# Four PSUM banks in one ring, shared by the row-maximum pass and the batch's small jobs, in an attention kernel

**Profile.** One profiled execution on the slowest core, in us unless ns is written; L12 is line 12 of the kernel. 1 busy time (PEld: TensorE's weight loads), 2 busy tenths in 40 slices (PEclk: granted clock), 3 DMA queues, 4 the chain that ended last, 5 costly groups with the idle time before them and its releaser, 6 DMA issues.

```text
span 1246.9 us, 23552 instructions
## 1 busy us (share of the span) xinstructions
PE 1146.2 (92%) x7461; PEld 498.5 (40%) x7461; DVE 1012.1 (81%) x3194; ACT 914.6 (73%) x2134; POOL 421.1 (34%) x631
## 2 busy tenths in 40 slices
PE   5499989999999999999999999999999999988664
PEld 2123433444344434543354434543454335334442
DVE  5588778888888888888888887888888888953898
ACT  4147767788777877687778777787768776876797
POOL 2013432235223521443223522352244321223586
PEclk9569999999999999999999999999999999999665
DMA  3732460305130343006120603033300611000123
GB/s 109 160 52 69 149 128 9 45 2 104 39 53 2 65 78 53 2 14 129 27 28 2 115 28 51 2 68 75 53 2 16 127 30 25 2 2 1 34 102 135
DMA packets 45818, 68.23 MB, mean 55 GB/s; under 512 B 10240, under 2 KB 27392, under 8 KB 45696
## 3 DMA queue, kind: packets, MB, share of 16 engines
q1 hardware_dynamic: 45696, 66.74, 26.1%
HBM read 41.81 MB, written 24.12 MB: 53 GB/s over the span
## 4 chain that ended last, share of the span: by engine, by line
PE 73%; POOL 6%; issue 6%; DVE 5%; DMA 4%; ACT 3%; SPq 2%; POOLq 0%; ACTq 0%; DVEq 0%
PE ps_o L585 21%; PE ps_t L567 19%; PE ps_m L553 18%; PE ps_j L536 4%; PE ps_j L508 3%; POOL qkv L1206 3%; PE ps_j L523 2%; ACT prob L754 2%; PE ps_j L503 2%; DMA scratch<-parts 2%; DMA qst<-max_rows 1%; DVE masked L937 1%; PE ps_j L530 1%; PE ps_j L497 1%; POOL z_rstd L1156 1%
## 5 line engine op out<-in xcount | busy, mean ns | idle before, releaser
L754 ACT ACTIVATE prob<-ps_t 128x512 f32<-128x512 f32 (+3 forms) x1536 | 686.9, 496 | 246.1 <-PE ps_t L567 242.0
L937 DVE CUSTOM_DVE_ANT_0 masked<-ps_m,causal 128x128 bf16<-128x128 f32 (+3 forms) x1024 | 446.9, 486 | 77.2 <-PE ps_m L553 70.3
L567 PE MATMUL ps_t<-qst,kst 99*128 99x512 bf16 (+3 forms) x1536 | 480.0, 330 | 8.4 <-DMA qst<-max_rows 6.5
L553 PE MATMUL ps_m<-kst,qst 96*128 96x512 bf16 (+3 forms) x1536 | 453.4, 336 | 23.8 <-DMA qst<-scratch 18.4
L941 DVE TENSOR_REDUCE maxes<-ps_m 128x1 f32<-128x512 f32 x512 | 331.6, 685 | 54.5 <-PE ps_m L553 49.6
L1171 POOL TENSOR_SCALAR_AFFINE_SELECT prob<-prob 128x512 f32<-128x512 f32 x256 | 163.1, 637 | 583.6 <-ACT prob L754 583.6
L585 PE MATMUL ps_o<-prob,vst 128*32 128x512 f32 (+3 forms) x3072 | 328.6, 500 | 4.0 <-ACT o_sb L763 2.7
L553 PEld LDWEIGHTS ps_m<-kst,qst 96*128 96x128 bf16 x1536 | 140.4, 98 | 285.2 <-DVE maxes L937 92.8
L567 PEld LDWEIGHTS ps_t<-qst,kst 99*128 99x128 bf16 x1536 | 147.8, 98 | 185.4 <-ACT prob L754 109.2
L585 PEld LDWEIGHTS ps_o<-prob,vst 128*32 128x32 f32 x3072 | 61.5, 108 | 130.9 <-issue 84.8
L937 DVE DVE_READ_ACCUMULATOR2_ANT maxes<- 128x1 f32 x1024 | 84.9, 83 | 0.0
(11 more groups left out here) (133 smaller groups left out, 891.4 us busy)
## 6 DMA issues: line engine op xcount, KB each, us to landing
qst<-scratch SPq DMA_DIRECT2D x192, 128.0 KB, 5.6
scratch<-parts SPq DMA_DIRECT2D x15, 768.0 KB, 5.8
rows<-in_L_attn_x_dram SPq DMA_DIRECT2D x8, 1024.0 KB, 8.5
kst<-scratch SPq DMA_DIRECT2D x48, 128.0 KB, 4.3
out_dram<-prob SPq DMA_DIRECT2D x8, 512.0 KB, 2.9
scratch<-parts SPq DMA_DIRECT2D x10, 384.0 KB, 4.0
out_dram<-s_sb SPq DMA_DIRECT2D x4, 512.0 KB, 2.9
out_dram<-resid SPq DMA_DIRECT2D x4, 512.0 KB, 2.9
```

What stands on the lines that cost most here:

```text
L553: last = pe.matmul(ps_m[:, g, n * length:(n + 1) * length], qst[u // 2][0:KROWS, NKV * (u % 2) + j, qt * P:(qt + 1) * P], kst[par][0:KROWS ...
L567: pe.matmul(ps_t[:, i % RING, q0:CHUNK], kst[par][:, head, kt * P:(kt + 1) * P], qst[u // 2][:, NKV * (u % 2) + head, c * CHUNK + q0:(c + ...
L754: act.activation(prob[:, n % 3, head, q0:CHUNK], ps_t[:, i % RING, q0:CHUNK], ACT.Exp, scale=DH ** -0.5).then_inc(exped, 1)
L937: last = dve.tensor_tensor_reduce(masked[:, i % 2, m * length:(m + 1) * length], view[:, m, :], causal[:, CHUNK - length:CHUNK], 1.0, NEG, ...
```

**Starting point.**

- time, median of 3 runs: 1248.49 us (1245.96 to 1254.57)
- profiled execution: its own time, its span: 1249.05 us, 1246.9 us
- TensorE clock granted, mean of the span: 0.951
- PE busy: 1146.2 us (92%)
- DVE busy: 1012.1 us (81%)
- ACT busy: 914.6 us (73%)
- POOL busy: 421.1 us (34%)

**Reference program.**

```python
xn = x * rsqrt(mean(x * x) + eps) * norm_w
q, k, v = heads(xn @ w_q) * rope, heads(xn @ w_k) * rope, heads(xn @ w_v)
scores = where(causal, q @ k.T / 4, -inf)
s = softmax(scores) @ v                  # the softmax takes the true row maximum
x = layernorm(x + (x + s @ w_o))
x8 = clip(round(x / x_scale), -128, 127) # x_scale from the largest |x| of the whole tensor
x = layernorm(x + (x8 @ w8.T) * x_scale * w_scale.T + bias)
```

**Change tried.** All PE writes that went to `ps_m` or `ps_j` within the batches are listed in PE's order (`job_ring`), and an entry's place modulo 4 is its bank. Before it writes an entry, PE waits until the entry four places earlier has been read, whichever engine reads it. Before, a maximum bank waited for the maximum bank three earlier, and a job for the job before it. The readers take the same bank. One wait is added on DVE, in the job `out`, for its own last such job. The number of PSUM banks (8) stays, as do the instructions that compute, and their order on each engine.

```diff
+JRING = 4
+def job_ring():
+    entries = []
+    for i in range(NMB + FIRST_LEAD):
+        entries.append(("bank", 0, i))
+        if i == NMB + 3:
+            entries.append(("max", 0, 0))
+    for b in range(NB):
+        jobs = jobs_of(b, b == 0, b == NB - 1)
+        for n in range(STEPS):
+            for slot in banks_at(n, b == 0):
+                for i in slot:
+                    over, i = divmod(i, UNITS * NMB)
+                    if b + over < NB:
+                        entries.append(("bank", b + over, i))
+            if n in jobs:
+                kind, i, of, _ = jobs[n]
+                entries.append((kind, of, i))
+    entries.append(("out", NB - 1, 2 * UNITS - 1))
+    return entries
...
-        ps_m = ctx.enter_context(nc.psum_tensor("ps_m", [P, RING, CHUNK], F32))
+        ps_m = ctx.enter_context(nc.psum_tensor("ps_m", [P, JRING, CHUNK], F32))
-        ps_j = ctx.enter_context(nc.psum_tensor("ps_j", [P, CHUNK], F32))
+        def ring_bank(kind, b, i):
+            return ps_m[:, PLACE[kind, b, i] % JRING]
...
+            def wait_place(kind, b, i):
+                at = PLACE[kind, b, i] - JRING
+                if at >= 0:
+                    kind, b, i = ENTRIES[at]
+                    if kind == "bank":
+                        pe.wait_ge(bank_read, b * UNITS * NMB + i + 1)
+                    else:
+                        wait_read(pe, kind, i, b)
...
-                g = i % RING
-                if i >= RING or not (isinstance(b, int) and b == 0):
-                    pe.wait_ge(bank_read, b * UNITS * NMB + i - RING + 1)
+                ring = ring_bank("bank", b, i)
+                wait_place("bank", b, i)
...
-                        job(kind, i, of, par ^ other, before)
-                        before = (kind, i, of)
+                        wait_place(kind, of, i)
+                        job(kind, i, of, par ^ other, None, ring_bank(kind, of, i))
...
                     o = bank_.rearrange("p (t j w) -> p t j w", t=4, w=VW)
+                    if b or i:
+                        dve.wait_ge(free["out"], b * 8 + i)
```

More of the change, by code:

```diff
@@ L70 @@
 RING = 3
-assert NMB % RING == 0 and UNIT_STEPS * NKV % RING == 0
+assert UNIT_STEPS * NKV % RING == 0
+JRING = 4
 SLOTS = NKV
@@ L182, in jobs_of @@
     return found
+def job_ring():
[17 more added lines that the diff above has]
+    return entries
+ENTRIES = job_ring()
+PLACE = {entry: at for at, entry in enumerate(ENTRIES)}
 def attention_ffn(nc, x, w_q, w_k, w_v, w_o, norm_w, w8, wscale, bias, rope, out):
@@ L268, in attention_ffn @@
         ps_t = ctx.enter_context(nc.psum_tensor("ps_t", [P, RING, CHUNK], F32))
-        ps_m = ctx.enter_context(nc.psum_tensor("ps_m", [P, RING, CHUNK], F32))
+        ps_m = ctx.enter_context(nc.psum_tensor("ps_m", [P, JRING, CHUNK], F32))
         ps_o = ctx.enter_context(nc.psum_tensor("ps_o", [P, CHUNK], F32))
-        ps_j = ctx.enter_context(nc.psum_tensor("ps_j", [P, CHUNK], F32))
-        ps_j_bf = ps_j[:, :].bitcast(BF16)
         banks_a = [ps_t[:, 0], ps_t[:, 1], ps_t[:, 2], ps_o[:, :]]
-        banks_b = [ps_m[:, 0], ps_m[:, 1], ps_m[:, 2], ps_j[:, :]]
+        banks_b = [ps_m[:, g] for g in range(JRING)]
+        def ring_bank(kind, b, i):
+            return ps_m[:, PLACE[kind, b, i] % JRING]
         def first_bank(n):
@@ L483, in _, with job @@
         def _(pe):
-            def job(kind, i, b, par, before, bank_=ps_j[:, :], tail=False):
+            def wait_place(kind, b, i):
[6 more added lines that the diff above has]
+                        wait_read(pe, kind, i, b)
+            def job(kind, i, b, par, before, bank_, tail=False):
                 if kind == "vT":
@@ L516, in job @@
                     pe.wait_ge(max_chain, (b * UNITS + i) * 4 + 4)
-                    last = pe.transpose(ps_j_bf[0:3 * NKV * TILES, 0:P],
+                    last = pe.transpose(bank_.bitcast(BF16)[0:3 * NKV * TILES, 0:P],
                                         max_parts[:, :, :].rearrange("p s n -> p (s n)"), ident_bf[:, :])
@@ L547, in bank @@
                     pe.wait_ge(q_in[u], b * 96 + 96)
-                g = i % RING
-                if i >= RING or not (isinstance(b, int) and b == 0):
-                    pe.wait_ge(bank_read, b * UNITS * NMB + i - RING + 1)
+                ring = ring_bank("bank", b, i)
+                wait_place("bank", b, i)
                 for n, j in enumerate(heads):
-                    last = pe.matmul(ps_m[:, g, n * length:(n + 1) * length],
+                    last = pe.matmul(ring[:, n * length:(n + 1) * length],
                                      qst[u // 2][0:KROWS, NKV * (u % 2) + j, qt * P:(qt + 1) * P],
@@ L606, in _ @@
                 if i == NMB + 3:
-                    job("max", 0, 0, 0, before)
+                    wait_place("max", 0, 0)
+                    job("max", 0, 0, 0, None, ring_bank("max", 0, 0))
             for head in range(NKV):
@@ L611, in batch @@
             def batch(b, par, prior, first, last):
-                before = ("max", 0, b)
                 jobs = jobs_of(b, first, last)
@@ L638, in _ @@
             b = NB - 1
-            job("out", 7, b, 1, ("wo", 1, b))
+            wait_place("out", b, 7)
+            job("out", 7, b, 1, None, ring_bank("out", b, 7))
             pe.wait_ge(bank_read, NB * UNITS * NMB)
@@ L696, in sumsq_pair, with job @@
                 act.activation(junk[:, t % 2], rows[:, b, t], ACT.Square, accum_out=sumsq[:, t:t + 1]).then_inc(sumsq_done, 1)
-            def job(kind, i, b, par, bank_=ps_j[:, :], tail=False):
+            def job(kind, i, b, par, bank_, tail=False):
                 if kind not in ("xT", "kv", "vT", "max", "sT"):
@@ L719, in job @@
                         act.wait_ge(max_in, (b * UNITS + i) * 48)
-                    act.activation(max_rows[:, :], ps_j_bf[0:3 * NKV * TILES, 0:P], ACT.Copy).then_inc(free["max"], 1)
+                    act.activation(max_rows[:, :], bank_.bitcast(BF16)[0:3 * NKV * TILES, 0:P], ACT.Copy).then_inc(free["max"], 1)
                 elif kind == "sT":
@@ L789, in _ @@
                            ACT.Copy).then_inc(w8T_done, 1)
-            job("max", 0, 0, 0)
+            job("max", 0, 0, 0, ring_bank("max", 0, 0))
             def batch(b, par, prior, first, last):
@@ L806, in batch @@
                             kind, i, of, other = jobs[n - 2]
-                            job(kind, i, of, par ^ other)
+                            job(kind, i, of, par ^ other, ring_bank(kind, of, i))
                         if not last and head in (SIDE_HEAD, 3) and 0 <= n - SUMSQ_STEP < 4:
@@ L877, in _, with job @@
         def _(dve):
-            def job(kind, i, b, par, bank_=ps_j[:, :]):
+            def job(kind, i, b, par, bank_):
                 if kind not in ("kv", "q", "out", "wo"):
@@ L930, in bank @@
                 n = len(heads)
-                view = ps_m[:, g, 0:n * length].rearrange("p (j k) -> p j k", j=n)
+                view = ring_bank("bank", b, i)[:, 0:n * length].rearrange("p (j k) -> p j k", j=n)
                 table = maxes[:, :, :].rearrange("p (j t) s -> p j t s", j=NKV)[:, heads[0]:heads[0] + n, qt]
@@ L1021, in _ @@
             b = NB - 1
-            job("out", 7, b, 1)
+            job("out", 7, b, 1, ring_bank("out", b, 7))
             for i in (2, 3):
```

**Predicted.** PE was taken to set the pace in the steady batches, DVE close behind. One 0.65 us reading won at one handover in each of 8 batches, taken as 5 us, gave 1243 us, range 1230 to 1255.

**After the run.** The edit saved 0.5% of the run time.

| | before | after |
|---|---|---|
| time, median of 15 runs each | 1248.49 us (1244.28 to 1254.57) | 1241.82 us (1237.65 to 1245.50) |
| ratio after / before, 95% interval | | 0.995 (0.9935 to 0.9965) |
| profiled execution: its own time, its span | 1249.05 us, 1246.9 us | 1242.46 us, 1240.2 us |

6.7 us, half a per cent. The changed kernel was timed a second time later: 1240.53 us (9 runs) against 1246.16 us (20 runs) of the kernel before on the same chip, ratio 0.9946 (0.9924 to 0.9968), 5.6 us. A ratio and its interval are worked out from all runs, so they need not be the quotient of the two medians.

The account below looks back on a forecast made before the run.

Parts of the forecast that it names:

- the 66 us of waits: Before PE's weight loads, waits for maximum banks DVE hasn't read: 66 us in 600, 11%, some 110 us over the batches; a ceiling.
- two thirds of the waits stay: Where a job lies among the last three entries, four places back is the same bank as three banks back: same wait.
- the gain in the steps from 31 to 47: Mostly job-free steps: one bank more of lead wins one DVE reading, about 0.65 us, each time PE takes over from DVE.
- A wait read from the chain: Wait of about half a microsecond at 611.38, claimed to lie within three banks of the max job and not to move.
- 0.65 us (a whole reading) at one handover a batch: PE taking over from DVE: 8 x 0.65 = 5 us; at two handovers 10 us, less if the max job's wait swallows it.
- The way to slower: Waits for ACT-read jobs don't merely come earlier: 15 jobs a batch cost PE 0.2 us each, 24 us, 1272 us; slower by over 1%: 0.13.

**Why the prediction was right, and in which parts it was not.**

The forecast was 1243 us with a range of 1230 to 1255; the kernel took 1241.82 us, against 1248.49 us before.

**The main cause.** The changed kernel is faster by half a per cent because TensorE may run one maximum bank further ahead of VectorE: of all that the change does, only the wait "four places back" instead of "three banks back" counts. With four shared banks but the old three-back wait the kernel took 1244.81 us against 1246.24 us for the kernel before (ratio 1.0008, interval 0.9992 to 1.0025), and its batch was 133.6 us long as before, against 133.1 us with the change. The waits for VectorE's readings before weight loads fell from 66.0 to 60.3 us in 600 us with the change, and not at all (65.9 us) without the longer distance. The Trainium skill's page "Perfetto Trace Analysis" says, under "Optimization Strategy", that the same gap repeating on the engine that should be saturated can mean too few buffers; the trace agrees, with the same gaps before a fifth bank after a job (0.33, 0.45 and 0.33 us), batch after batch, which one bank more takes away.

**What bounds it: right.** The prediction took TensorE as the pace with VectorE close behind, and the 66 us of waits as a ceiling of which most passes while TensorE still streams. The waits lost 5.7 us in 600, while the starts show about 2 us won in the same stretch (0.45 us for each batch of 133 us): of the waits that went, about a third was time.

**How many waits stay: about half, not two thirds.** The prediction counted 3.25 banks a step and 31 jobs in 48 steps, crowded into the first 30, and took it that two thirds of the waits stay as they were. Listed in order, of the 156 banks of a steady batch 75 wait for the same bank as before, 72 for an earlier reading and 9 for a later entry; only three of the 72 won time.

**Where: half right.** It placed the gain in the steps from 31 to 47, where jobs are rare. Two of the three places lie there, the third among the jobs at step 10.

**A wait read from the chain and put in the wrong place: wrong.** The prediction said that a wait of 0.45 us, at 611.38 us in the critical chain of the profile before, lies within three banks of the job for the maxima and would stay. It was before the fifth bank after that job and is one of the three that went. The chain lists only what lay on it, so counting banks in it gives too few; the timeline has all.

**The size of one win: too large, the number of wins too small.** 0.65 us (a whole reading) at one handover a batch, 8 x 0.65 = 5 us, was the sum. A win is 0.21 to 0.27 us, since VectorE was already well into that reading when TensorE came for the bank, and there are three a batch, 0.45 us net. Two errors offset each other, so that the sum came near the measured gain is in part luck: about 4.3 us by the starts of all matmuls. With the load of the maxima taken out of both kernels, which makes their batches repeat within 0.01 us up to the sixth, the ring wins 0.59 us a batch and the medians differ by 4.8 us.

**The way to slower: it exists and is nearly free, as the prediction held likelier.** It said that a bank's wait for a job that ScalarE reads mostly only comes earlier. A bank does wait so (0.39 us of idle before its weight load, once in most batches), and the 0.44 us that the next job waited for the same reading before the change are gone: 0.26 us are lost and 0.25 us won again, against the feared 0.2 us at each of 15 jobs. What costs more was not foreseen: a job can now wait for a maximum bank that VectorE reads, which gives back 0.14 us a batch.

**What stays open.** 4.3 us are accounted for; measured were 6.7 us, and 5.6 us or 4.4 us in the second comparison, depending on which runs of the kernel before are taken. The same kernel against itself differed by 0.27% and 0.13% (2.1 and 1.3 us between medians). A late load of the maxima (up to 4 us instead of 1.8 us) cost 0.4 to 2 us in these profiles, and 3 to 5 us where half clock followed; all three profiles of the kernel before and both of the changed kernel have some, mostly at the same units. The first profile of the kernel before happens to have one more stretch of half clock, besides the one of 3.4 to 6.8 us that every profile with the load has in its first batch. Over the six batch lengths from the second batch to the eighth, the three profiles of the kernel before are 5.5, 3.7 and 4.6 us longer than six steady batches, the two of the changed kernel 2.3 and 3.4 us, and the one with the old three-back wait 6.2 us. At the start of the sixth batch a load took 3.75, 3.45 and 3.77 us in the kernel before, and at most 2.3 us in the changed one. So the traces lean towards late loads that cost less after the change, by about 2 us in the mean, which would account for most of the rest; but five profiles are too few to show it, and no run names a cause.

**What to carry to other kernels.**

A deeper ring was worth the few places at which its longer distance reached past a reading that was still going on, not the sum of the waits that the profile shows before the producer (here about 4 us in the whole run, against 66 us of such waits in 600 us alone). Find them by asking, for each wait of a repeated stretch, which earlier reading ended it and whether one place more would reach past that. If a ring is shared with other work, each guest takes the extra place back for the next four entries, and may itself wait for a reading that it did not wait for before. To see a gain below the scatter between runs, subtract the starts of the same instructions in two traces, and test with a cause of the scatter removed from both kernels.

**What the runs showed of the hardware that was not expected.**

A load of 8 KB between two places of the core's memory (three of them a unit) took 1.8 us from issue to landing in the median of 96 and up to 3.8 us in the first profile of the kernel before. One of them that came 2 us late cost more than its delay: TensorE stood still for 1.6 us at 747.4 to 749.0 us, and from 749.9 us on its granted clock was 1.2 GHz for 3.4 us, in which matmuls of 512 columns started 0.43 us apart instead of 0.22 us:

```profile
748.00:752.00 4.00, 3.01 (x15) 0.89 (x16) 1.48 (x5) 1.68 (x3) 0.23 (x1) 0.74 0.00 0
```

(PE busy, weight loads, DVE, ACT, POOL, and then the mean granted clock, 0.74.) After waits for the same load in the two other profiles of the kernel before, of 1.25 us and 1.59 us, the clock stayed at 2.4 GHz. With the old three-back wait in the changed kernel, a wait of 1.57 us in another batch was followed by 6.8 us at 1.2 GHz. So waits of nearly the same length were followed by a fall of the clock in some places and not in others; why, no run shows.
